# Weighted-sum pieces placed between pairs of score chunks, and GpSimd's subtraction cut in four

**Profile.** One profiled execution on the slowest core, in us unless ns is written; L12 is line 12 of the kernel. 1 busy time (PEld: TensorE's weight loads), 2 busy tenths in 40 slices (PEclk: granted clock), 3 DMA queues, 4 the chain that ended last, 5 costly groups with the idle time before them and its releaser, 6 DMA issues.

```text
span 2735.8 us, 34584 instructions
## 1 busy us (share of the span) xinstructions
PE 2517.3 (92%) x11342; PEld 2044.4 (75%) x11342; DVE 1834.0 (67%) x2668; ACT 1120.2 (41%) x1569; POOL 1018.9 (37%) x296
## 2 busy tenths in 40 slices
PE   5999999999999999999999999999999999996789
PEld 3777777777777777777777777777777777765677
DVE  7767667676766767676675766767576676572568
ACT  3444344443444444444444444444344444331423
POOL 3254443535435353443534444242433435220000
PEclk8999999999999999999999999999999999998579
DMA  9767778687776867767676866767677676658237
GB/s 218 191 179 188 183 196 193 170 202 189 185 178 197 193 177 195 186 180 188 188 198 174 203 172 177 176 169 182 171 180 172 179 174 169 174 138 120 39 67 149
DMA packets 377510, 476.08 MB, mean 174 GB/s; under 512 B 48707, under 2 KB 265795, under 8 KB 374853
## 3 DMA queue, kind: packets, MB, share of 16 engines
q1 hardware_dynamic: 373894, 454.68, 68.1%
q0 software_dynamic: 3584, 20.97, 2.3%
HBM read 467.74 MB, written 7.86 MB: 174 GB/s over the span
## 4 chain that ended last, share of the span: by engine, by line
PE 67%; DVE 15%; issue 8%; ACT 5%; DMA 3%; SPq 1%; POOL 0%; ACTq 0%; DVEq 0%
PE ps L960 22%; PE ps L962 21%; PE ps L961 21%; DVE ch_lo L737 10%; ACT ch_hi L517 2%; ACT nat_hi L540 2%; DVE blk_max L754 1%; DMA raw<-in_L_attn_Wv_dram 1%; DVE tr L733 1%; DMA raw<-in_ctx_dram 1%; PE ps L969 1%; DMA q_t<-qk_dram 1%; SPq L325 1%; PE ps L990 1%; PE ps L1135 1%
## 5 line engine op out<-in xcount | busy, mean ns | idle before, releaser
L459 POOL TENSOR_TENSOR nat_lo<-raw,nat_hi 128x2048 fp32r<-128x2048 f32 x200 | 921.7, 4609 | 1269.5 <-ACT nat_hi L540 1269.5
L737 DVE TENSOR_TENSOR ch_lo<-tr,ch_hi 128x512 fp32r<-128x512 f32 x848 | 782.0, 927 | 168.0 <-ACT ch_hi L517 165.6
L960 PE MATMUL ps<-ch_hi,xt_hi 128*128 128x512 f32 x1696 | 697.0, 411 | 136.8 <-DVE ch_lo L737 134.3
L517 ACT CAST ch_hi<-tr 128x512 fp32r<-128x512 f32 x848 | 516.2, 620 | 743.3 <-DVE tr L733 372.6
L775 DVE SCALAR_TENSOR_TENSOR acc<-acc,alpha,ps 128x512 f32<-128x512 f32 x392 | 292.6, 747 | 583.2 <-PE ps L962 583.0
L962 PE MATMUL ps<-ch_hi,xt_lo 128*128 128x512 f32 x1696 | 675.4, 398 | 0.0
L961 PE MATMUL ps<-ch_lo,xt_hi 128*128 128x512 f32 x1696 | 675.1, 398 | 0.0
L540 ACT CAST nat_hi<-raw 128x2048 fp32r<-128x2048 f32 x208 | 397.3, 1910 | 620.4 <-PE ps L962 353.1
L960 PE MATMUL ps<-nat_hi,pt_hi 128*128 128x512 f32 x1568 | 610.9, 390 | 1.4 <-DVE pt_lo L667 1.4
L962 PE MATMUL ps<-nat_hi,pt_lo 128*128 128x512 f32 x1568 | 610.6, 389 | 0.0
L961 PE MATMUL ps<-nat_lo,pt_hi 128*128 128x512 f32 x1568 | 610.5, 389 | 0.0
(11 more groups left out here) (125 smaller groups left out, 913.4 us busy)
## 6 DMA issues: line engine op xcount, KB each, us to landing
quart<-in_ctx_dram SPq DMA_DIRECT2D x392, 512.0 KB, 9.0
raw<-in_ctx_dram SPq DMA_DIRECT2D x196, 1024.0 KB, 5.1
wq_in<-in_L_attn_Wq_dram POOLq DMA_DIRECT2D x16, 1024.0 KB, 5.5
quart<-in_L_ffn_W_base_dram SPq DMA_DIRECT2D x32, 512.0 KB, 8.6
wq_dram<-wq_out POOLq DMA_DIRECT2D x16, 256.0 KB, 8.6
raw<-in_L_attn_Wk_dram SPq DMA_DIRECT2D x4, 1024.0 KB, 5.3
raw<-wq_dram SPq DMA_DIRECT2D x4, 1024.0 KB, 5.4
raw<-in_L_attn_Wv_dram SPq DMA_DIRECT2D x4, 1024.0 KB, 16.7
```

Of the source, the lines that this page charges most:

```text
L459: pool.tensor_tensor(nat_lo[:, j], raw[:, j % 2], nat_hi[:, j].bitcast(F32), ALU.subtract).then_inc(nat_ready[j], 1)
L517: act.copy(ch_hi[:, c % RING_CH, :], tr[:, c % RING_TR, :]).then_inc(chunk_hi, 1)
L737: dve.tensor_tensor(ch_lo[:, c % RING_CH, :], tr[:, c % RING_TR, :], ch_hi[:, c % RING_CH, :].bitcast(F32), ALU.subtract).then_inc(chunk_s ...
L960: pe.matmul(out_, a_hi, b_hi, start=start, stop=False)
```

**Old kernel.**

- median of 3 runs: 2737.11 us
- the profiled execution, its span: 2735.8 us
- TensorE matmul busy: 2517.3 us (92%)
- VectorE busy: 1834.0 us (67%)
- ScalarE busy: 1120.2 us (41%)
- GpSimd busy: 1018.9 us (37%)
- mean granted TensorE clock: 0.958 of full speed
- mean busy share of the DMA engines in the stream: 0.69 to 0.74

**Reference program.**

```python
def _L0_xattn_ref(query, key):            # query 256 x 2048 (normalised), key 25088 x 2048
    a = jnp.einsum('bqd,bkd->bqk', query, key)
    e = jax.nn.softmax(a, axis=-1)
    c = jnp.einsum('bqk,bkd->bqd', e, key)
    return c
...
x = x + _L0_xattn_ref(_layernorm(x, axis=-1), ctx_4096)
x = x + _L0_attn_ref(_layernorm(x, axis=-1), ...)     # 256 tokens, after the stream
x = x + _L0_ffn_ref(_layernorm(x, axis=-1), ...)
```

**Modification.** The eight pieces of a block's weighted sum are no longer in one row. Pieces 0 to 5 come after score chunks 5, 7, 9, 11, 13 and 15 of the turn, and pieces 6 and 7 after score chunks 1 and 3 of the turn that follows. VectorE's additions into `acc`, ScalarE's rounding of the raw rows and the loads follow that order (pieces 2 and 3 of the raw rows are rounded in the following turn), and `alpha` gets a second buffer. VectorE transposes a chunk steadily, 3 ahead, and takes both maxima at the start of a turn. GpSimd's subtraction of a 128x2048 piece is issued as four of 128x512.

```diff
+        PIECE_AFTER = {5: 0, 7: 1, 9: 2, 11: 3, 13: 4, 15: 5}
+        LATE_AFTER = {1: 6, 3: 7}
...
             def lo_piece(j, ready):
                 pool.wait_ge(nat_hi_ready, ready)
-                pool.tensor_tensor(nat_lo[:, j], raw[:, j % 2], nat_hi[:, j].bitcast(F32), ALU.subtract).then_inc(nat_ready[j], 1)
+                for t in range(KT):
+                    last = pool.tensor_tensor(nat_lo[:, j, t], raw[:, j % 2, t], nat_hi[:, j, t].bitcast(F32), ALU.subtract)
+                last.then_inc(nat_ready[j], 1)
...
 (ScalarE)
-            ROWS = {10: (0, 1, 2), 11: (3,)}
+            def late_row_piece(turn, j):
+                hi_piece(j, turn.times(16), turn.times(8, 2 * j + 2 - 16), out_ready)
+            ROWS = {11: 0, 15: 1}
...
                     if c == LEAD and not turn.first:
                         for q in range(TT):
                             softmax(turn, q)
-                    if c in (5, 6) and not turn.first:
-                        probs_group(turn, c - 5)
+                        if lagging:
+                            late_row_piece(turn, 2)
+                    if c in (6, 7) and not turn.first:
+                        probs_group(turn, c - 6)
+                    if c == 7 and lagging:
+                        late_row_piece(turn, 3)
...
 (VectorE)
-            following = {3: [6], 4: [], 5: [7], 6: [8], 7: [9], 8: [10], 9: [11], 10: [12, 13]}
-            following.update({c: [c + AHEAD] for c in range(11, DC + LEAD)})
+            ADD_AFTER = {9: 0, 11: 1, 13: 2, 15: 3, 17: 4}
+            ADD_LATE_AFTER = {3: 5, 5: 6, 7: 7}
...
                     lo_chunk(turn.times(DC, c), c)
+                    n = c + AHEAD
+                    if n < DC or not turn.last:
+                        transpose_chunk(turn.times(DC, n), n, turn.times(16 * QR, 16 * QR * (2 if n >= DC else 1)))
...
+                    if c in ADD_LATE_AFTER and lagging:
+                        add_late_piece(turn, ADD_LATE_AFTER[c])
...
-                        add_pieces(turn, range(0, 3))
-                    transposes(c)
-                    if c == 10 and not turn.first:
-                        add_pieces(turn, range(3, 8))
+                    if c in ADD_AFTER and not turn.first:
+                        add_pieces(turn, (ADD_AFTER[c],))
...
 (TensorE)
                 for c in range(DC):
                     chunk_scores(turn, c)
+                    if c in LATE_AFTER and lagging:
+                        late_piece(turn, LATE_AFTER[c])
                     if c in (2, 3) and not turn.first:
                         probs_group(turn, c - 2)
-                    if c == 6 and not turn.first:
-                        weighted_rows(turn)
+                    if c in PIECE_AFTER and not turn.first:
+                        weighted_piece(turn, PIECE_AFTER[c])
```

More of the change, by code:

```diff
@@ L160, in perceiver_block @@
         blk_max = sb("blk_max", [P, TT])
-        alpha = sb("alpha", [P, TT])
+        alpha = sb("alpha", [P, 2, TT])
         row_sum = sb("row_sum", [P, TT])
@@ L287, in __init__ @@
                 self.over = isinstance(i, int) and 2 * i + 1 + step == NB
+                self.second = isinstance(i, int) and 2 * i + 1 + step == 1
             def times(self, n, plus=0):
@@ L303, in perceiver_block, with in_pairs @@
         FIRST = Turn(-1, 1)
+        START = (Turn(0, 0), Turn(0, 1))
         PAIRS = (NB - 3) // 2
         REST = (Turn(PAIRS, 0), Turn(PAIRS, 1))
-        def in_pairs(eng, work, start=0, end=PAIRS):
+        PIECE_AFTER = {5: 0, 7: 1, 9: 2, 11: 3, 13: 4, 15: 5}
+        LATE_AFTER = {1: 6, 3: 7}
+        def in_pairs(eng, work, start=1, end=PAIRS):
             with eng.Fori(start, end) as i:
@@ L343, in _, with next_quarters, next_block @@
                 load_rows(j, ctx_rows(0, j))
-            def stream(turn, rows_src, quarter_src):
-                sp.wait_ge(chunk_transposed, turn.times(DC, CH))
-                load_quarters(0, quarter_src(0))
+            def next_quarters(turn, h, src):
+                sp.wait_ge(chunk_transposed, turn.times(DC, CH * (h + 1)))
+                load_quarters(h, src)
+            def next_block(turn):
+                quarter = ctx_quarter
+                next_quarters(turn, 0, quarter(turn.times(KB, KB), 0))
+                if not turn.first and not turn.second:
+                    for j in range(2):
+                        sp.wait_ge(nat_ready[j + 2], turn.times(1))
+                        load_rows(j, ctx_rows(turn.times(KB), j))
+                if not turn.first:
+                    next_quarters(turn, 1, quarter(turn.times(KB, KB), 1))
                 for j in range(2):
@@ L352, in stream @@
                     load_rows(j + 2, ctx_rows(turn.times(KB), j + 2))
-                def second_half():
-                    sp.wait_ge(chunk_transposed, turn.times(DC, DC))
-                    load_quarters(1, quarter_src(1))
                 if turn.first:
[L359 to L368, removed]
+                    next_quarters(turn, 1, quarter(turn.times(KB, KB), 1))
+                    for j in range(2):
+                        sp.wait_ge(nat_ready[j + 2], turn.times(1, 1))
+                        load_rows(j, ctx_rows(turn.times(KB, KB), j))
             next_block(FIRST)
+            for turn in START:
+                next_block(turn)
             in_pairs(sp, next_block)
@@ L375, in _ @@
             next_block(REST[0])
-            stream(REST[1], lambda j: wk_rows[:, 4 * j:4 * j + 4, :],
-                   lambda h: (lambda a: w_quart[0, h, a]))
+            last_row0 = REST[1].times(KB)
+            next_quarters(REST[1], 0, lambda a: w_quart[0, 0, a])
+            for j in range(2):
+                sp.wait_ge(nat_ready[j + 2], NB - 1)
+                load_rows(j, ctx_rows(last_row0, j))
+            for j in range(2):
+                sp.wait_ge(nat_ready[j], NB)
+                load_rows(j + 2, ctx_rows(last_row0, j + 2))
             sp.wait_ge(chunk_used, DC * NB)
             sp.dma_start(x_nat[:], x_dram).then_inc(x_again, 16)
+            for j in range(2):
+                sp.wait_ge(nat_ready[j + 2], NB)
+                load_rows(j, wk_rows[:, 4 * j:4 * j + 4, :])
             sp.wait_ge(chunk_transposed, DC * NB)
@@ L478, in _ @@
                 pool.wait_ge(wq_stored, i * 16 + 16)
-            in_pairs(pool, split_block, DC, PAIRS)
+            in_pairs(pool, split_block, start=DC)
             for turn in REST:
@@ L548, in softmax @@
                                accum_out=row_sum[:, q:q + 1]).then_inc(probs_ready, 1)
-                act.activation(alpha[:, q:q + 1], neg_max[:, old, q:q + 1], ACT.Exp,
+                act.activation(alpha[:, new, q:q + 1], neg_max[:, old, q:q + 1], ACT.Exp,
                                bias=neg_max[:, new, q:q + 1], scale=-1.0).then_inc(alpha_ready, 1)
@@ L556, in row_piece @@
                 hi_piece(j, turn.times(16, 16), turn.times(8, 2 * j + 2 - 8), None if turn.first else out_ready)
-            ROWS = {10: (0, 1, 2), 11: (3,)}
-            FIRST_ROWS = {4: (0,), 6: (1,), 13: (2,), 16: (3,)}
+            def late_row_piece(turn, j):
+                hi_piece(j, turn.times(16), turn.times(8, 2 * j + 2 - 16), out_ready)
+            FIRST_ROWS = {4: 0, 6: 1, 13: 2, 16: 3}
+            ROWS = {11: 0, 15: 1}
             def iteration(turn):
+                lagging = not turn.first and not turn.second
                 for c in range(LEAD, DC if turn.last else DC + LEAD):
@@ L568, in iteration @@
                             softmax(turn, q)
-                    if c in (5, 6) and not turn.first:
-                        probs_group(turn, c - 5)
-                    for j in (FIRST_ROWS if turn.first else ROWS).get(c, ()):
-                        row_piece(turn, j)
+                        if lagging:
[4 more added lines that the diff above has]
+                        late_row_piece(turn, 3)
+                    rows = FIRST_ROWS if turn.first else ROWS
+                    if c in rows:
+                        row_piece(turn, rows[c])
             hi_layer_norm(0)
@@ L577, in _ @@
             iteration(FIRST)
+            for turn in START:
+                iteration(turn)
             in_pairs(act, iteration)
@@ L583, in _ @@
                 softmax(end, q)
+            late_row_piece(end, 2)
             for q in range(TT):
                 probs_group(end, q)
+            late_row_piece(end, 3)
             def wk_pieces(*pieces):
@@ L764, in rescale @@
                 dve.wait_ge(alpha_ready, turn.times(TT))
-                dve.tensor_tensor(denom_s[:, :], denom[:, :], alpha[:, :], ALU.mult).then_inc(denom_scaled, 1)
+                dve.tensor_tensor(denom_s[:, :], denom[:, :], alpha[:, 1 - turn.parity, :], ALU.mult).then_inc(denom_scaled, 1)
                 dve.wait_ge(denom_scaled, turn.times(1))
@@ L774, in add_pieces, with add_late_piece @@
                     dve.wait_ge(out_ready, turn.times(8, v + 1 - 8))
```

(50 more changed lines are left out.)

**Effect.** Faster: a run takes 6.5% less time than it did.

The changed kernel takes 2558.84 us (median of 4 runs, 2554.41 to 2560.45) against 2733.7 us for the kernel before (4 runs): a ratio of 0.9349, 95% interval 0.9325 to 0.9373, so 6.5% faster. The forecast was 2589 us with a range of 2560 to 2655: the right direction, and 30 us too slow.

What follows compares the result with a forecast made beforehand. TensorE was taken to set the stream's pace, held up by a wait once a block; 3.2 us less over 48 blocks is 154 us, 6 us left for new waits and the end: 2737 - 148 = 2589 us, range 2560 to 2655.

Steps and rivals of the forecast that it cites:

- What the time came from: Stream: VectorE's ch_lo, held 4.64 us behind GpSimd's last 128x2048 subtraction as score chunks restart, costs TensorE 2.4 us a block.
- The change acts on two causes: Stream: the held ch_lo, and eight weighted-sum pieces in one row during which VectorE can't work ahead; the change addresses both.
- VectorE gets its turn between two GpSimd instructions: Beside GpSimd's quarter subtractions: VectorE gets in between them, so a ch_lo is held 1.2 us and not 4.6.
- the prediction's way to the other side: VectorE doesn't get in between GpSimd's quarters; 1 us more TensorE wait per block, about 2785 us; slower given chance 0.04.
- The estimate of a quarter, 1.15 us: GpSimd's subtraction of a quarter size: about 1.15 us, by the same rate as the whole one.
- the size of the new block in the sum: Stream: a block goes from a mean of about 48.2 us to 45.0 us, 3.2 us less.
- its 2.5 us gap: TensorE's wait in the 47.60 us block, taken off to get the new block of 45.0 us.
- 154: Stream: the gain in us over 48 blocks, at 3.2 us less a block.
- The head: First turn, up to the first block's maximum: the prediction's sum has no term for it.
- The end: End of the stream: changes by a few microseconds either way.
- the 6 us held back for new waits: Whole kernel: 6 us left in the sum for new short waits and the end.
- the 148 us forecast: Whole kernel: the total gain, taken from 2737 us to give 2589 us.

**Why the prediction was right in direction and 30 us too slow.**

**What the time came from: right.** The prediction said that the kernel loses about 2.4 us of TensorE time a block because VectorE's subtraction `ch_lo` is held behind GpSimd's 128x2048 subtraction just when the score chunks start again. That is the main cause of the measured gain. With the fourth of these subtractions cut to its first quarter, and nothing else changed, the old kernel took 2575.93 us against 2739.28, 94% of its time, and a block 44.7 us. (That cut also lets some loads go out earlier; the loads of the transposed layout sent out earlier by themselves gave nothing, 2740.78 us.) In the changed kernel TensorE's idle time in the stream fell from 119.9 to 3.3 us. In the trace of before `ch_lo`, with both inputs in SBUF, took 4.64 us beside a 4.57 us subtraction, while the addition with one input in PSUM stayed at 0.75 us when it started inside a subtraction of that size. The Trainium skill, "SBUF — State Buffer", section "SBUF: two separate sides", says that a VectorE operation with two SBUF inputs and a GpSimd operation that reads SBUF exclude each other for a whole instruction; the trace agrees for one instruction against one, but 4.33 us beside a burst of 1.3 us quarters (below) is more than one instruction.

**The change acts on two causes, the held `ch_lo` and the row of eight pieces that leaves VectorE no lead: right, and more strictly than it was put.** The prediction did not say what each part of the change does alone. GpSimd's quarters alone made the kernel slower, 2776.7 us (ratio 1.0142); the new order alone gave 0.6%, 2722.05 us; together they give 6.5%. The quarters alone remove the long `ch_lo` but take GpSimd longer, and in the old load order that made VectorE wait 144.1 us for loads of the transposed layout. With these loads moved forward the quarters gave 2632.35 us. The order alone spreads whole subtractions over the turn, so that about three `ch_lo` a block take 4.7 us and TensorE waits 100.1 us for `pt_lo`. The load order belongs to the cause as a condition and gives nothing by itself (2740.78 us, ratio 1.0006).

**VectorE gets its turn between two GpSimd instructions: right as a rule, with exceptions.** The prediction took this from a `ch_lo` at 1222.66 in the kernel before, which took 0.98 us beside these two short additions of GpSimd:

```profile
1221.52 1.60 POOL L472 TENSOR_TENSOR wq_in<-wq_in 128x512 f32<-128x512 f32 x1
1223.04 1.60 POOL L473 TENSOR_TENSOR wq_in<-wq_in 128x512 f32<-128x512 f32 x1
```

It starts inside the first and ends 0.60 us after the second has started. In the changed kernel 750 of the 765 `ch_lo` of the stream took 0.64 to 1.8 us, so the prediction's way to the other side, that VectorE does not get in between the quarters, did not happen. The mean over the whole kernel still rose from 927 to 1120 ns, since more of them met a subtraction. The other 15, once in two blocks up to 1421 us and none later, were held to the end of a burst (four quarters one after the other), 4.33 us at 1243.34. It cost TensorE nothing, since the ring of four chunks and the pieces between the chunks covered it.

**The estimate of a quarter, 1.15 us: a little low.** A quarter by itself took 1.26 to 1.30 us and stepped by 1.25 us, so four take 5.0 us and not 4.6, and about 6 us with VectorE in between. With the loads in the new order there was room for it.

**The step that failed: the size of the new block in the sum.** The prediction took one block of 47.60 us with the clock at full speed, took off its 2.5 us gap and called the rest, 45.0 us, the new block. It measured 44.5 us, and the mean block fell by 3.6 us and not by 3.2. (47.60 less 2.5 is 45.1; with that the forecast would have been 2594 us, still further off.) The gap was not all that the block had to lose. From the end of its wait to the end of the next it took 47.51 us. The step across the wait was 2.49 us longer than in the flow, and the first step behind it 0.11 us longer. From the start of the second group of transposes to the next chunk it took 0.73 us, from the first group's 0.35:

```profile
1280.54 0.60 PE L969 MATMUL ps<-ident,probs 128*128 128x128 f32 x4
1280.89 0.48 PE L960 MATMUL ps<-ch_hi,xt_hi 128*128 128x512 f32 x1
...
1282.37 0.60 PE L969 MATMUL ps<-ident,probs 128*128 128x128 f32 x4
1283.10 0.50 PE L960 MATMUL ps<-ch_hi,xt_hi 128*128 128x512 f32 x1
```

Without these 2.98 us it is 44.5 us, what the changed kernel takes.

So the stream gave 172.0 us, with the moved matmuls counted back, and not 154. TensorE's idle time gave 116.6 us of that, 2.4 us a block, as the prediction had it. The slower steps that went with the waits, about 55 us or 1.2 us a block, were sized too small: the sum had 0.8 us a block for them, the 3.2 us less the 2.4 us of wait. Matmuls at the lower clock are about 24 us of them, 0.5 us a block. The prediction had covered these by starting from the mean of two blocks, one with the lower clock in it; what it left out are the slower first steps and the losses around the transposes. These steps are read from the rows: 0.42 to 0.43 us for a matmul after the granted clock had fallen to 1.2 GHz, 0.23 us in the flow. The Trainium skill, "TensorE: Matmul & The Clock Gate", section "Wait — 56ns, not 53.3ns?", gives 426.7 ns for 512 columns on the slow level and 215.7 ns on the fast one; the first agrees with the trace, the second is 5% under the 227 ns that this kernel's matmuls step by.

**The head: put at nothing. The end: too small.** The prediction's sum had no term for the first turn, and the first block's maximum comes 12.9 us earlier. TensorE's waits for `ch_lo` there go up to 5.7 us before. With the quarters alone the maximum came 8.6 us earlier (64.3 us), but one wait of 5.7 us stayed; with the new order alone it came 4.9 us earlier (68.0 us). Behind the last maximum 15.4 us are lost, more than the few microseconds of the forecast. The last two pieces of raw rows are now rounded there, and what follows them comes later. TensorE's waits there, before (2380 to 2510 us) and after (2180 to 2330 us):

```profile
PE ps L960 <- DVE nat_lo L837: 13.4, 1, 13.4
PE ps L969 <- DVE x_nat L702: 4.9, 1, 4.9
...
PE ps L960 <- POOL nat_lo L459: 0.7, 1, 0.7
```

```profile
PE ps L1004 <- DVE nat_lo L881: 17.0, 1, 17.0
PE ps L1004 <- POOL nat_lo L475: 8.7, 2, 8.2
```

The projections wait 8.0 and 3.6 us longer for their weights' `nat_lo`, and the 4.9 us wait for `x_nat` is gone; the 34 matmuls that moved behind the last maximum take 7.7 us. That makes 14.4 of the 15.4 us; what remains was not taken apart. In sum: 18.0 us more than forecast from the stream, 12.9 us from the head and the 6 us held back for new waits, less the 7.7 us that the end lost beyond the moved matmuls, make the 29.2 us by which the gain (177.2 us between the profiled executions) went beyond the 148 us forecast.

**The range.** Its low end, 2560 us, was only 29 us under the centre, the high end 66 us over it. The floor could have been worked out from the matmul steps themselves: 16 times 12 matmuls at 2.72 us are 43.5 us, and two groups of transposes with the slower steps behind them add some 0.45 us each, so 44.4 us a block, 0.1 us under what was measured.

**What to carry to other kernels.**

- Where a VectorE operation with two SBUF inputs shows a duration that is that of a GpSimd operation beside it, read the stream's loss from the longest wait that it makes on the critical engine, and from the slower steps behind that wait, not from the gap alone.
- Cutting the blocking operation in pieces makes it longer in sum (4.6 to 5.0 us here, 6 with the other engine in between); look at what waits for its end, loads in a queue above all, before doing it alone. Here a cut that was worth 6.5% together with a new order lost 1.4% by itself.
- Work out the floor of a block from the steps of the bounding engine, and compare it with a block of the trace less its gaps: what is left between the two are losses not yet found.

**What the runs showed of the hardware that was not expected.**

Between back-to-back GpSimd instructions VectorE is usually let in, but not always. In the burst from 1242.08 the quarters start at 1242.08, 1243.33, 1244.58 and 1245.83, and `ch_lo` starts at 1243.34, 0.01 us after the second one, and ends at 1247.67, 0.56 us after the fourth. Two boundaries went by without it. In the burst from 1215.83 `ch_lo` starts at 1216.30, in the middle of the first quarter, and ends 0.55 us after it, and the second quarter, which overlaps it, takes 1.75 us.

The 15 long ones come about 89 us apart, once in two blocks, in the burst that follows GpSimd's own load of Wq; the last such load is issued at 1419.5 us and the last long one starts at 1421.3. All 15 start between 0.12 us before and 0.02 us after the start of the second quarter of a burst, and no other `ch_lo` of the stream does; those that start 0.05 to 0.09 us after a quarter's start took 1.7 to 1.8 us. Two that start 0.02 and 0.12 us before a third quarter took 0.7 us. So the length goes with the moment of arrival at the burst's first boundary. That this moment decides is a guess from one trace; no run moves it.
